# A vision block on eight cores: zero products first, plain float32 projections for two feeds, all orders anew

**Trace summary.** One profiled execution on the slowest core, in us unless ns is written; L12 is line 12 of the kernel. 1 busy time (PEld: TensorE's weight loads), 2 busy tenths in 40 slices (PEclk: granted clock), 3 DMA queues, 4 the chain that ended last, 5 costly groups with the idle time before them and its releaser, 6 DMA issues.

```text
span 111.6 us, 1926 instructions; the slowest of 8 cores (109.4 to 111.6 us)
## 1 busy us (share of the span) xinstructions
PE 92.1 (83%) x654; PEld 83.5 (75%) x654; DVE 77.9 (70%) x185; ACT 51.5 (46%) x129; POOL 54.1 (48%) x127
## 2 busy tenths in 40 slices
PE   0000499989999899989989999689999899999970
PEld 0000499989989896979869989569898699999960
DVE  1144676000591699999999999999977738898841
ACT  4000001020001434346459864898997696548630
POOL 8910000000499228777853999999965651300000
PEclk9999999999999999999999999999999999999999
DMA  3999999999999999999999993030000030000221
GB/s 53 273 243 294 321 324 326 287 248 375 383 305 313 333 342 328 342 329 357 337 337 324 358 328 123 0 108 0 0 6 0 0 108 0 0 9 26 82 57 54
DMA packets 5128, 22.41 MB, mean 201 GB/s; under 512 B 623, under 2 KB 1711, under 8 KB 5118
## 3 DMA queue, kind: packets, MB, share of 16 engines
q1 hardware_dynamic: 5092, 22.19, 61.3%
q10 hardware_dynamic: 26, 0.09, 0.3%
HBM read 21.08 MB, written 1.20 MB: 200 GB/s over the span
## 4 chain that ended last, share of the span: by engine, by line
PE 52%; DVE 17%; POOL 14%; DMA 8%; issue 3%; SPq 2%; ACTq 1%; ACT 0%; POOLq 0%; DVEq 0%
PE ps L594 47%; DVE pooled L511 10%; DMA cf<-full 8%; POOL h_lo L1088 6%; PE ps L737 2%; POOL inv_std L1054 2%; PE ps L754 1%; POOL inv_std L1078 1%; PE ps L772 1%; SPq L431 1%; POOL phat_split L408 1%; DVE g_stack L496 1%; DVE f_stack L502 1%; POOL phat_split L405 1%; SPq L444 1%
## 5 line engine op out<-in xcount | busy, mean ns | idle before, releaser
L511 DVE TENSOR_REDUCE pooled<-xs 128x49 f32<-128x784 f32 x48 | 44.0, 959 | 5.6 <-DMA xs<-x 5.6
L594 PE MATMUL ps<-cf 128*128 128x120 f32 x98 | 19.5, 339 | 12.6 <-DMA cf<-full 12.6
L594 PEld LDWEIGHTS ps<-cf 128*128 128x128 f32 x98 | 16.6, 242 | 13.0 <-DMA cf<-full 12.6
L594 PE MATMUL ps<-h_hi,w_parts 128*128 128x392 f32 (+1 forms) x90 | 23.0, 320 | 0.0
L594 PE MATMUL ps<-h_lo,w_parts 128*64 128x392 f32 (+3 forms) x60 | 17.7, 317 | 0.1
L975 ACT ACTIVATE h_f<-ps 128x392 f32<-128x392 f32 (+1 forms) x30 | 12.9, 438 | 7.6 <-PE ps L594 6.7
L594 PEld LDWEIGHTS ps<-h_hi,w_parts 128*128 128x128 f32 x90 | 15.4, 190 | 0.6
L1069 POOL TENSOR_TENSOR u_split<-p_tok,zero 98x48 fp32r<-98x48 f32 x8 | 2.3, 282 | 26.4 <-ACT p_tok L920 26.4
L1078 POOL TENSOR_TENSOR inv_std<-var,minus_half 98x2 f32<-98x2 f32 x8 | 5.9, 740 | 9.4 <-DVE var L557 9.3
L1088 POOL TENSOR_TENSOR h_lo<-h_f,h_hi 128x392 fp32r<-128x392 f32 x10 | 10.3, 1041 | 0.0
L594 PEld LDWEIGHTS ps<-h_lo,w_parts 128*64 128x64 f32 (+1 forms) x60 | 9.7, 162 | 0.6 <-POOL h_lo L1088 0.4
(11 more groups left out here) (129 smaller groups left out, 180.2 us busy)
## 6 DMA issues: line engine op xcount, KB each, us to landing
xs<-x SPq DMA_DIRECT2D x24, 784.0 KB, 20.1
out<-out_a SPq DMA_DIRECT2D x3, 196.0 KB, 1.9
w0t<-wfc SPq DMA_DIRECT2D x1, 576.0 KB, 19.2
w_f<-wproj SPq DMA_DIRECT2D x1, 576.0 KB, 22.8
wqkv_sb<-wqkv SPq DMA_DIRECT2D x1, 432.0 KB, 8.3
out<-out_b SPq DMA_DIRECT2D x3, 98.0 KB, 2.1
out<-out_a SPq DMA_DIRECT2D x2, 98.0 KB, 1.7
out<-out_b SPq DMA_DIRECT2D x2, 49.0 KB, 2.2
```

The costliest lines, as they stand in the source:

```text
L511: dve.tensor_reduce(pooled[:, g, at], xs[:, g % XBUFS, at], AX.X, ALU.add).then_inc(reduced, 1)
L594: return pe.matmul(o, a, b, start=start, stop=stop)
```

**Old kernel.**

| what | before |
|---|---|
| median of 3 runs | 113.49 us (113.27 to 114.63) |
| span of the profiled execution, slowest core | 111.6 us |
| TensorE busy | 92.1 us (83%) |
| VectorE busy | 77.9 us (70%) |
| ScalarE busy | 51.5 us (46%) |
| GpSimd busy | 54.1 us (48%) |
| DMA, share of 16 engines | 61.3%, 22.41 MB |
| chain that ended last | PE 52%, DVE 17%, POOL 14%, DMA 8% |
| of it, GpSimd's low parts (L1088) | 6% |
| granted clock of TensorE | full in all 40 slices |

**Reference program.**

```python
pooled = x.reshape(64, 12, 14, 16, 14, 16).sum(axis=(3, 5))      # x: 64 x 12 x 224 x 224
h = einsum('bcij,ce->bije', pooled, channel_weights)             # 64 x 196 tokens x 192
# attention, one head, on the layer norm of h
qkv = einsum('bnd,de->bne', layernorm(h), W_qkv) + b_qkv
q, k, v = qkv split in three of 192
h = h + softmax(q @ k.T / sqrt(192)) @ v
# MLP, weights times masks mixed from alpha_e, alpha_r
hidden = gelu(layernorm(h) @ W0.T + b0)                          # 192 -> 768, tanh form
h = h + hidden @ W1.T + b1                                       # 768 -> 192
```

**Patch.** TensorE no longer waits for the constants before its first products; it runs four 512-column products of zeros as soon as GpSimd has filled their tile, and the idle products read that tile too. Feeds 0 and 1 are projected by two plain float32 products per unit, straight from the gelu's float32 result and the float32 weights, so their second gelu, high and low parts and the join of the lower output part fall away. Ahead of the first `sum_rows` five idle products stand in place of fourteen; in all there are 48 in place of 61. `load_full` comes first in the DMA order, and the loads of the MLP weights two to six image loads later. The orders of all engines are written anew.

```diff
-HIGH_BY_DVE = frozenset(range(10, 30))
-LOW_BY_DVE = frozenset(range(10, 30))
+PLAIN = frozenset({0, 1})
+PLAIN_UNITS = frozenset(HT * f + t for f in PLAIN for t in range(HT))
+SPLIT_UNITS = tuple(u for u in range(HT * 5) if u not in PLAIN_UNITS)
+HIGH_BY_DVE = frozenset(SPLIT_UNITS)
+LOW_BY_DVE = frozenset(SPLIT_UNITS)
...
 SP_ORDER = (
-    ("load", 0), ("load_wqkv",), ("load_biases",), ("load", 1), ("load_full",), ("load", 2), ("load", 3), ("load", 4),
-    ("load", 5), ("load_wfc",), ("load", 6), ("load", 7), ("load_wproj",),
+    ("load_full",), ("load", 0), ("load_wqkv",), ("load_biases",), ("load", 1), ("load", 2), ("load", 3), ("load", 4),
+    ("load", 5), ("load", 6), ("load", 7), ("load", 8), ("load", 9), ("load_wfc",), ("load", 10), ("load", 11),
+    ("load", 12), ("load", 13), ("load_wproj",), ("load", 14), ("load", 15), ("load", 16), ("load", 17), ("load", 18),
...
 PE_ORDER = (
-    ("idle_from",), ("idle", 3, 5), ("turn_cw",), ("idle", 3, 2), ("coefficients0",), ("idle", 3, 4), ("queries_keys",),
-    ("token_matrix",), ("idle", 3, 2), ("lane_matrix",), ("idle", 3, 1), ("sum_rows", 0), ("coefficients1",),
-    ("bases",), ("idle", 3, 2), ("turn_phat", 0), ("idle", 3, 2), ("scores", 0), ("idle", 3, 5), ("turn_probs", 0),
...
+    ("warm", 4), ("turn_cw",), ("coefficients0",), ("idle", 3, 1), ("queries_keys",), ("idle", 3, 1),
+    ("token_matrix",), ("idle", 3, 2), ("lane_matrix",), ("idle", 3, 1), ("coefficients1",), ("bases",),
+    ("sum_rows", 0), ("idle", 3, 15), ("sum_rows", 1), ("turn_phat", 0), ("turn_basis",), ("idle", 3, 2),
...
-            def idle_from():
-                pe.wait_ge(cf_landed, 16)
+            def warm(n):
+
+                pe.wait_ge(blank, 1)
+                for _ in range(n):
+                    mm(ps[:, 3], nothing[:, 0:128], nothing[:])
...
-                    mm(ps[:, bank, 512 - IDLE_N:], ident, ident[:, 0:IDLE_N])
+                    mm(ps[:, bank, 512 - IDLE_N:], nothing[:, 0:128], nothing[:, 0:IDLE_N])
...
+            def project_plain(f, t):
 
                 unit = HT * f + t
                 if unit == 0:
+                    pe.wait_ge(setup_pool, POOL_W1)
+                pe.wait_ge(gelu_done, unit + 1)
+                h = h_f32[:, unit % H_BUFS, 0:columns(f)]
+                mm(ps[0:OUT_B, out_bank(f) + 1, 0:columns(f)], w1_f32[:, t, OUT_A:EMBED], h, False,
+                   t == HT - 1).then_inc(projected, 1)
+                mm(ps[0:OUT_A, out_bank(f), 0:columns(f)], w1_f32[:, t, 0:OUT_A], h, False,
+                   t == HT - 1).then_inc(projected, 1)
...
-                    act.wait_ge(*split_done(unit - H_BUFS))
+                    if unit - H_BUFS not in PLAIN_UNITS:
+                        act.wait_ge(*split_done(unit - H_BUFS))
...
-                if unit not in HIGH_BY_DVE:
+                if unit not in HIGH_BY_DVE and unit not in PLAIN_UNITS:
...
+            def take_b(f):
+                at = TOKENS * FEEDS[f][0]
+                if f == 0:
+                    act.wait_ge(setup_pool, POOL_BIAS)
+                act.wait_ge(projected, 2 * HT * (f + 1) - 1)
+                act.activation(out_b[:, at:at + columns(f)], ps[0:OUT_B, out_bank(f) + 1, 0:columns(f)], ACT.Identity,
+                               bias=b_proj[0:OUT_B, 1:2]).then_inc(plain_b_ready, 1)
```

More of the change, by code:

```diff
@@ L120 @@
 IDLE_N = 120
-FILLS = 18
+FILLS = 17
 SP_ORDER = (
-    ("load", 0), ("load_wqkv",), ("load_biases",), ("load", 1), ("load_full",), ("load", 2), ("load", 3), ("load", 4),
-    ("load", 5), ("load_wfc",), ("load", 6), ("load", 7), ("load_wproj",),
-) + tuple(("load", g) for g in range(8, LOADS)) + tuple(
-    ("send", f, part) for f in range(len(FEEDS)) for part in range(2))
+    ("load_full",), ("load", 0), ("load_wqkv",), ("load_biases",), ("load", 1), ("load", 2), ("load", 3), ("load", 4),
+    ("load", 5), ("load", 6), ("load", 7), ("load", 8), ("load", 9), ("load_wfc",), ("load", 10), ("load", 11),
+    ("load", 12), ("load", 13), ("load_wproj",), ("load", 14), ("load", 15), ("load", 16), ("load", 17), ("load", 18),
+    ("load", 19), ("load", 20), ("load", 21), ("load", 22), ("load", 23), ("send", 0, 0), ("send", 0, 1),
+    ("send", 1, 0), ("send", 1, 1), ("send", 2, 0), ("send", 2, 1), ("send", 3, 0), ("send", 3, 1), ("send", 4, 0),
+    ("send", 4, 1),
+)
@@ L129 @@
 DVE_ORDER = (
     ("centre",), ("reduce", 0, 0), ("reduce", 0, 1), ("reduce", 1, 0), ("reduce", 1, 1), ("reduce", 2, 0),
[L131 to L149, removed]
@@ L150 @@
-    ("high_part", 4, 1), ("low_part", 4, 1), ("high_part", 4, 2), ("low_part", 4, 2), ("join_out", 3),
+    ("reduce", 2, 1), ("reduce", 3, 0), ("reduce", 3, 1), ("reduce", 4, 0), ("centre_basis",), ("norm1", 0),
+    ("reduce", 4, 1), ("reduce", 5, 0), ("reduce", 5, 1), ("norm1", 1), ("maxima", 0), ("reduce", 6, 0),
+    ("reduce", 6, 1), ("reduce", 7, 0), ("reduce", 7, 1), ("reduce", 8, 0), ("context", 0), ("maxima", 1),
+    ("reduce", 8, 1), ("reduce", 9, 0), ("reduce", 9, 1), ("stack_g2",), ("reduce", 10, 0), ("norm1", 2),
@@ new lines @@
+    ("norm2", 0), ("reduce", 10, 1), ("reduce", 11, 0), ("reduce", 11, 1), ("context", 1), ("norm1", 3),
+    ("reduce", 12, 0), ("stack_f",), ("norm2", 1), ("maxima", 2), ("maxima", 3), ("reduce", 12, 1), ("reduce", 13, 0),
+    ("context", 2), ("reduce", 13, 1), ("context", 3), ("reduce", 14, 0), ("reduce", 14, 1), ("reduce", 15, 0),
+    ("reduce", 15, 1), ("reduce", 16, 0), ("norm2", 2), ("norm2", 3), ("reduce", 16, 1), ("reduce", 17, 0),
+    ("reduce", 17, 1), ("reduce", 18, 0), ("reduce", 18, 1), ("norm1", 4), ("norm1", 5), ("reduce", 19, 0),
@@ new lines @@
+    ("reduce", 19, 1), ("reduce", 20, 0), ("reduce", 20, 1), ("reduce", 21, 0), ("reduce", 21, 1), ("maxima", 4),
+    ("reduce", 22, 0), ("reduce", 22, 1), ("maxima", 5), ("norm1", 6), ("reduce", 23, 0), ("reduce", 23, 1),
+    ("context", 4), ("norm1", 7), ("context", 5), ("scale_p", 7), ("norm2", 4), ("norm2", 5), ("maxima", 6),
+    ("maxima", 7), ("context", 6), ("context", 7), ("high_part", 2, 0), ("low_part", 2, 0), ("high_part", 2, 1),
+    ("high_part", 2, 2), ("norm2", 6), ("low_part", 2, 1), ("low_part", 2, 2), ("high_part", 2, 3), ("norm2", 7),
@@ new lines @@
+    ("low_part", 2, 3), ("high_part", 2, 4), ("low_part", 2, 4), ("high_part", 2, 5), ("low_part", 2, 5),
+    ("scale_u", 7), ("high_part", 3, 0), ("high_part", 3, 1), ("low_part", 3, 0), ("low_part", 3, 1),
+    ("high_part", 3, 2), ("low_part", 3, 2), ("high_part", 3, 3), ("join_out", 2), ("low_part", 3, 3),
+    ("high_part", 3, 4), ("high_part", 3, 5), ("low_part", 3, 4), ("low_part", 3, 5), ("high_part", 4, 0),
+    ("low_part", 4, 0), ("high_part", 4, 1), ("low_part", 4, 1), ("high_part", 4, 2), ("low_part", 4, 2),
@@ L151 @@
     ("high_part", 4, 3), ("low_part", 4, 3), ("high_part", 4, 4), ("low_part", 4, 4), ("high_part", 4, 5),
-    ("low_part", 4, 5), ("join_out", 4),
+    ("low_part", 4, 5), ("join_out", 3), ("join_out", 4),
 )
 PE_ORDER = (
-    ("idle_from",), ("idle", 3, 5), ("turn_cw",), ("idle", 3, 2), ("coefficients0",), ("idle", 3, 4), ("queries_keys",),
-    ("token_matrix",), ("idle", 3, 2), ("lane_matrix",), ("idle", 3, 1), ("sum_rows", 0), ("coefficients1",),
-    ("bases",), ("idle", 3, 2), ("turn_phat", 0), ("idle", 3, 2), ("scores", 0), ("idle", 3, 5), ("turn_probs", 0),
@@ new lines @@
+    ("token_matrix",), ("idle", 3, 2), ("lane_matrix",), ("idle", 3, 1), ("coefficients1",), ("bases",),
+    ("sum_rows", 0), ("idle", 3, 15), ("sum_rows", 1), ("turn_phat", 0), ("turn_basis",), ("idle", 3, 2),
+    ("scores", 0), ("idle", 3, 7), ("turn_phat", 1), ("turn_probs", 0), ("idle", 3, 3), ("weigh", 0), ("scores", 1),
+    ("gram_basis",), ("idle", 3, 5), ("turn_u", 0), ("idle", 3, 4), ("sum_rows", 2), ("turn_probs", 1),
+    ("apply_g2", 0), ("weigh", 1), ("fold_f",), ("sum_rows", 3), ("turn_u", 1), ("idle", 7, 3), ("apply_g2", 1),
@@ new lines @@
+    ("turn_phat", 2), ("turn_uhat", 0), ("idle", 7, 2), ("scores", 2), ("turn_phat", 3), ("idle", 7, 2),
+    ("scores", 3), ("turn_uhat", 1), ("turn_probs", 2), ("turn_probs", 3), ("add_resid", 0), ("weigh", 2),
+    ("hidden", 0, 0), ("weigh", 3), ("turn_u", 2), ("hidden", 0, 1), ("hidden", 0, 2), ("project_plain", 0, 0),
+    ("turn_u", 3), ("hidden", 0, 3), ("project_plain", 0, 1), ("project_plain", 0, 2), ("apply_g2", 2),
+    ("hidden", 0, 4), ("hidden", 0, 5), ("apply_g2", 3), ("project_plain", 0, 3), ("project_plain", 0, 4),
@@ new lines @@
+    ("project_plain", 0, 5), ("turn_uhat", 2), ("turn_uhat", 3), ("sum_rows", 4), ("hidden", 1, 0), ("sum_rows", 5),
+    ("hidden", 1, 1), ("add_resid", 1), ("hidden", 1, 2), ("project_plain", 1, 0), ("project_plain", 1, 1),
+    ("hidden", 1, 3), ("turn_phat", 4), ("project_plain", 1, 2), ("turn_phat", 5), ("hidden", 1, 4), ("hidden", 1, 5),
+    ("scores", 4), ("project_plain", 1, 3), ("scores", 5), ("sum_rows", 6), ("project_plain", 1, 4),
+    ("turn_probs", 4), ("turn_probs", 5), ("weigh", 4), ("sum_rows", 7), ("weigh", 5), ("turn_u", 4),
```

(109 more changed lines are left out.)

**Forecast.** Bound by image stream and vector-side engines (GpSimd's chain) to about 75 us, then TensorE: 6.6 us off GpSimd's chain less 2.8 us of added TensorE time is 3.8 us, giving 109.7 us, range 105.8 to 113.4 us.

**Effect.** New time over old: 1.083, so slower.

The changed kernel takes 123.42 us (median of 4 runs, 122.86 to 124.44) against 113.53 us before; the ratio is 1.083, 95% interval 1.074 to 1.091. It is slower by 9.9 us. The slowest core of the profiled execution now has a span of 121.0 us, the eight cores lie between 115.5 and 121.0 us, and TensorE's mean granted clock is 0.83 to 0.87 on all of them, where it was 0.99 or more before.

A forecast was written before the change was run, and what follows sets the result against it.

The forecast's parts named there:

- The wait for the constants and nine idle products go, about 4 us of setup: Setup on TensorE: the constants' wait until 12.6 us and nine of fourteen idle products go, about 4 us.
- Of that little reaches the end, since the stream goes on until 68.5 us: Image loads keep all bytes and run to about 68.5 us, so little of the 4 us reaches the end directly.
- GpSimd's low parts leave the chain, and 6.6 us with them: Feeds 0 and 1: GpSimd loses ten low parts, about 10 us; 6.6 us, 6% of the span, leaves the chain.
- A plain product takes about 0.7 us: TensorE, feeds 0 and 1: a 392-column plain product takes about 0.7 us; 24 of them take 16.8 us.
- the added TensorE time: TensorE gets 6.8 us more: plain products 16.8 us, in place of 60 split ones at 10 us.
- Some 4 us of the added TensorE time fit where idle products stood: Of TensorE's 6.8 us more, some 4 us fit where idle products stood or setup ended early; 2.8 us stay.
- The strongest way to the other side: TensorE limits from 45 us without slack; 6.8 us less 3 us lands on the end, 117.3 us; slower by over 2%: 0.13.

**Why the prediction was wrong.**

**The main cause of the outcome is the plain float32 products.** Put alone into the kernel before, with its orders and a recorded clock of 0.992 or more, they made it slower by 7.8 us (121.68 against 113.85 us, ratio 1.071, interval 1.066 to 1.075), where the whole change cost 9.9 us. TensorE spends 20.4 us on 24 of them, where 60 split products of 392 columns at 0.18 us took about 10.7 us. The start of the first MLP feed did not move (59.62 against 59.30 us); the stretch from there to the last product grew from 48.5 to 56.2 us. The changed kernel takes 56.7 us for it. In its own orders, too, the stretch hangs on these products: with half of each left out it took 52.4 us in place of 56.9 us, on cores whose clock stayed full.

**The second cause is a half clock on TensorE, which took the gain of the earlier start away.** On the slowest core, setup runs some 5 us ahead of the kernel before until 36 us. Then the granted clock falls at 39 us and stays at half until 56 us, and feed 0 starts at 60.57 us. With 46 more idle products the clock stays full from 30 us on, feed 0 starts at 54.98 us, and the kernel takes 118.08 us, 3.6 us over the kernel before it was timed with (114.50 us).

Set beside each other, the plain products add 7.8 us; the rest of the change with the clock held by 46 more idle products takes 4.2 us off (3.6 less 7.8); and without them the time is 6.3 us higher (9.9 less 3.6), which is put down to the half clock. That is 9.9 us by construction: the 9.9, 7.8 and 3.6 us are measured, each against the kernel before, the other two are what is left between them, and it is assumed that the plain products cost the same in both orders.

Step by step:

- *The wait for the constants and nine idle products go, about 4 us of setup.* Right, and a little low: the first product of the attention scores (`scores`) comes at 31.78 us in place of 36.76 us.
- *Of that little reaches the end, since the stream goes on until 68.5 us.* Wrong. With 16 more idle products and the same loads, the eight cores started the first feed at 50.3 to 55.4 us and began the last product 56.1 to 57.9 us later. The core that started at 50.29 us had a span of 110.1 us, the slowest one of the changed kernel, which started at 60.57 us, 121.0 us. Time gained ahead of the first feed does reach the end.
- *GpSimd's low parts leave the chain, and 6.6 us with them.* The low parts left the chain, and the time did not follow. With the plain products alone GpSimd's load fell from 54.1 to 43.7 us and the kernel became slower. **This is the step that failed: the credit of 6.6 us.** In its place the runs show TensorE setting the pace from the first feed on: before, it was idle for only 1.8 us of those 48.5 us, and with the plain products alone its 8.6 us of added busy time came out at the end but for 0.9 us. A piece of GpSimd on the chain had been taken off at its full length, as if nothing stood just beside it.
- *A plain product takes about 0.7 us.* It takes about 0.81 us. The term was 16.8 us and measures 20.4 us; the added TensorE time is about 9 us (8.6 us of busy time from the first feed to the last product), not 6.8 us.
- *Some 4 us of the added TensorE time fit where idle products stood.* Wrong for the old orders: 0.9 us of idle time was taken up, and 7.8 us came out at the end.
- *The clock.* The sum had no term for it, although the change takes 13 idle products away. By the balance above it is worth 6.3 us; the start of the first feed moved by 5.6 us of that on the slowest core.
- *The strongest way to the other side, that TensorE is the limit and has no slack,* was the true mechanism. It stood at 117.3 us, since its plain products were too cheap, it took 3 us off for idle products that go, and the clock was missing.

How the clock came to fall on the slowest core. Windows of the changed kernel, TensorE alone, on both sides of the fall (length and busy us, records, granted clock, DMA share, GB/s):

```profile
38.75:39.00 0.25, 0.00 (x0) 1.00 1.01 401
39.00:39.25 0.25, 0.18 (x1) 0.56 1.53 452
39.25:39.50 0.25, 0.25 (x3) 0.50 0.97 276
```

TensorE stands still from 37.87 to 39.06 us, and waits for a VectorE instruction of 24 columns that takes 0.18 us elsewhere. VectorE and GpSimd of the changed kernel at that time:

```profile
37.63 1.38 DVE L560 TENSOR_TENSOR u_split<-u_tok,u_split 98x24 fp32r<-98x24 f32 x1
```

```profile
36.21 2.76 POOL L1072 TENSOR_TENSOR w0t<-w0t,coef 97x1536 f32<-97x1536 f32 x1 [2.59 <-ACT basis_t L926]
```

The VectorE instruction ends at 39.01 us, 0.04 us after GpSimd's at 38.97 us. With 46 more idle products it took 2.47 us and again ended with GpSimd's. The Trainium skill, page "SBUF — State Buffer", section "SBUF: two separate sides", says that VectorE instructions with two SBUF inputs and GpSimd contend for one pair of ports, which the first holds for its whole instruction. The trace agrees: the VectorE instruction reads two SBUF tiles, began after GpSimd's and ended with it. In the kernel before, GpSimd's instruction ran from 31.93 to 34.69 us, beside patch sums of VectorE with one input each, which took no longer than elsewhere (4.47 us for five in both kernels).

This collision is not what the fall needs. It stands on cores 0, 1, 3 and 6. On cores 2, 4, 5 and 7 the same VectorE instruction took 0.18 to 0.30 us; there TensorE stood still for 1.21 to 1.22 us a little later, for patch sums, and the clock fell between 40 and 45 us all the same. On the slowest core, idle products put at this stop, with others elsewhere, kept the clock full.

Not every fall has a stop in front of it. At 90.2 us the clock fell after 3.5 us of products of 14 to 98 columns with one wait of 0.24 us; in the kernel before, the clock held in the same part of the work. What made the difference there was not tried.

What stays open: the price of the plain products inside the new orders. Putting the split form back there gave 136.92 us, with new waits of 3.9 and 3.0 us and a clock of 0.73 to 0.82, so that run doesn't answer it. Halving them gave 0.3 us in the time, but 4.5 us in the stretch from the first feed on cores whose clock stayed full; what the other half costs was not measured.
